# An attention tower on one core: the loop over pairs of head and layer written out, with constants in place of registers

**Profiler page.** The page is one execution under the profiler, slowest core; times in us unless marked ns, Lnnn a source line. Parts: engine busy times, 40 slices in busy tenths (PEclk is TensorE's granted clock), DMA queues, the critical chain, the costliest instruction groups (busy, mean ns, idle before and its releaser), DMA issues.

```text
span 791.8 us, 17078 instructions
## 1 busy us (share of the span) xinstructions
PE 767.9 (97%) x5035; PEld 653.5 (83%) x5035; DVE 601.4 (76%) x2251; ACT 439.4 (55%) x783; POOL 141.6 (18%) x275
## 2 busy tenths in 40 slices
PE   4899999999999999999999999999999999989998
PEld 3688888888888888888888888888888888867886
DVE  7978777777777777777777777777777778886896
ACT  2365555555555555555556555555555555556752
POOL 4132211111111111111111111111111108131000
PEclk9999999999999999999999999999999999999999
DMA  6210000000000000000000000000000000000000
GB/s 195 87 47 14 2 15 0 13 0 13 0 13 0 13 0 13 0 13 0 13 0 13 0 13 0 13 0 10 3 1 13 0 0 1 1 1 1 15 20 20
DMA packets 14694, 11.49 MB, mean 15 GB/s; under 512 B 1648, under 2 KB 12464, under 8 KB 14512
## 3 DMA queue, kind: packets, MB, share of 16 engines
q1 hardware_dynamic: 14432, 10.71, 4.4%
q10 hardware_dynamic: 240, 0.52, 0.2%
HBM read 7.02 MB, written 1.05 MB: 10 GB/s over the span
## 4 chain that ended last, share of the span: by engine, by line
PE 89%; DVE 9%; issue 1%; POOL 1%; ACT 0%; DMA 0%; SPq 0%; DVEq 0%
PE bank L369 27%; PE bank L398 9%; PE bank L382 8%; PE bank L358 7%; PE bank L356 7%; PE bank L357 7%; PE bank L390 3%; PE bank L416 2%; PE bank L583 2%; PE bank L584 2%; PE bank L407 2%; PE bank L409 2%; PE bank L408 2%; PE bank L585 2%; PE bank L427 1%; DVE stats L854 1%
## 5 line engine op out<-in xcount | busy, mean ns | idle before, releaser
L369 PEld LDWEIGHTS bank<-val,prob 128*128 128x128 f32 x2048 | 257.9, 191 | 14.1 <-ACT prob L642 0.3
L848 DVE CUSTOM_DVE_ANT_0 bank<-bank,key_mask 128x512 f32<-128x512 f32 x256 | 173.9, 709 | 119.3 <-PE bank L382 119.0
L369 PE MATMUL bank<-val,prob 128*128 128x129 f32 x2048 | 259.3, 275 | 0.0
L642 ACT ACTIVATE prob<-bank,key_bias 128x512 f32<-128x512 f32 x256 | 175.9, 687 | 103.7 <-PE bank L358 94.6
L382 PE MATMUL bank<-zh,th 128*128 128x512 f32 x256 | 117.0, 487 | 1.5 <-ACT th L681 0.8
L356 PE MATMUL bank<-th,zh 128*128 128x512 f32 x256 | 108.8, 425 | 0.0
L681 ACT ACTIVATE th<-bank,some_key 128x512 fp32r<-128x512 f32 x64 | 44.0, 688 | 111.5 <-PE bank L409 111.5
L358 PE MATMUL bank<-th,zl 128*128 128x512 f32 x256 | 101.0, 395 | 0.0
L357 PE MATMUL bank<-tl,zh 128*128 128x512 f32 x256 | 100.6, 393 | 0.0
L1139 POOL TENSOR_TENSOR veps<-mv,eps_in 128x4 f32<-128x4 f32 x64 | 13.0, 203 | 461.4 <-DVE mv L859 461.4
L398 PE MATMUL bank<-wvo,zT 128*128 128x128 f32 x512 | 76.0, 293 | 1.2 <-ACT zT L660 1.2
(11 more groups left out here) (163 smaller groups left out, 1043.0 us busy)
## 6 DMA issues: line engine op xcount, KB each, us to landing
X<-X SPq DMA_DIRECT2D x4, 768.0 KB, 3.8
mask_b<-in_mask_BS_i SPq DMA_DIRECT2D x1, 1024.0 KB, 4.5
w_raw<-in_L_tok_Wq SPq DMA_DIRECT2D x16, 64.0 KB
w_raw<-in_L_tok_Wk SPq DMA_DIRECT2D x16, 64.0 KB
w_raw<-in_L_tok_Wv SPq DMA_DIRECT2D x16, 64.0 KB
w_raw<-in_L_tok_Wo SPq DMA_DIRECT2D x16, 64.0 KB
out_h<-acc_out SPq DMA_DIRECT2D x16, 64.0 KB, 1.5
ids_b<-in_x ACTq DMA_DIRECT2D x1, 256.0 KB, 3.4
```

Source lines behind the costliest of these rows:

```text
L369: mm = pe.matmul(OB[c // 2][:, c % 2, :], prob[kc][:, c * P:(c + 1) * P], val[b][:, kc, :], start=(kc == 0 and c % 2 == 0), stop=(kc == NC ...
L642: act.activation(prob[kc][:, :], SC[kc % 2][:, :], ACT.Exp, bias=key_bias[:, b * NC + kc:b * NC + kc + 1]).then_inc(exp_done, 1)
L848: dve.tensor_tensor_reduce(out=sa, in0=sa, in1=key_mask[:, b, :], scale=1.0, scalar=-3e38, op0=ALU.add, op1=ALU.max, accum_out=mcol[:, c:c ...
```

**Old kernel.**

- median of 3 runs: 794.37 us (793.99 to 794.63)
- span of the profiled execution: 791.8 us
- instructions in the trace: 17078
- PE matmul busy: 767.9 us (97%)
- PE weight load busy: 653.5 us (83%)
- DVE busy: 601.4 us (76%)
- ACT busy: 439.4 us (55%)
- POOL busy: 141.6 us (18%)
- chain that ended last: PE 89%, DVE 9%, issue 1%, POOL 1%
- granted TensorE clock: at least 9 tenths in all 40 slices

**Task.**

```python
def run_head(hp):
    wq, bq_, wk, bk_, wv, bv_, wo, bo_, g, b = hp
    x = enc_input
    for l in range(L):
        xn = _layernorm(x, g[l], b[l])
        q = xn @ wq[l] + bq_[l]
        k = xn @ wk[l] + bk_[l]
        v = xn @ wv[l] + bv_[l]
        scores = jnp.einsum('bqd,bkd->bqk', q, k) * scale
        scores = jnp.where(mask3 == 0, NEG_INF, scores)
        a = jax.nn.softmax(scores, axis=-1)
        o = jnp.einsum('bqk,bkd->bqd', a, v) @ wo[l] + bo_[l]
        x = x + o
    return x
heads = jax.vmap(run_head)((Wq, bq, Wk, bk, Wv, bv, Wo, bo, ln_scale, ln_bias))
h = _layernorm(heads.mean(0), final_scale, final_bias)
h = h + attn(_layernorm(h))   # one plain attention without weights
h = h + ffn(_layernorm(h))    # 16 experts, each token to one of them, with a capacity
```

**Change tried.**

`run_steps` no longer makes a hardware loop: pairs -1 to 15 are one Python loop, so every step is written out on every engine. Since g is then always an integer, each `wait_ge` has a constant, the addresses of weights, norm scales and biases are constants, and `apart` no longer emits its increment (`isinstance(n, int)` holds).

```diff
         def run_steps(step):
 
             def run(eng):
-                for g in (-1, 0):
+                for g in range(-1, NG):
                     for j in range(B):
                         step(g, j)
-                with eng.Fori(1, NG - 1) as g:
-                    for j in range(B):
-                        step(g, j)
-                for j in range(B):
-                    step(NG - 1, j)
                 step(NG, 0)
             return run
...
-                    sp.dma_start(w_raw[:, k, :], v[bass.ds(i, 1), :, :].rearrange("o a b -> a (o b)")).then_inc(ld_w, 16)
-                sp.dma_start(bo_row[:, :], bo.rearrange("h l d -> (h l) d")[bass.ds(i, 1), :]).then_inc(ld_w, 16)
+                    sp.dma_start(w_raw[:, k, :], v[i, :, :]).then_inc(ld_w, 16)
+                sp.dma_start(bo_row[:, :], bo.rearrange("h l d -> (h l) d")[i:i + 1, :]).then_inc(ld_w, 16)
...
-                pool.tensor_copy(lncol[:, 0:1], cols[:, bass.ds(ROW_LNS + gw, 1)])
-                pool.tensor_copy(lncol[:, 1:2], cols[:, bass.ds(ROW_LNB + gw, 1)]).then_inc(lncol_ready, 1)
+                pool.tensor_copy(lncol[:, 0:1], cols[:, ROW_LNS + gw:ROW_LNS + gw + 1])
+                pool.tensor_copy(lncol[:, 1:2], cols[:, ROW_LNB + gw:ROW_LNB + gw + 1]).then_inc(lncol_ready, 1)
...
-                pool.tensor_copy(bias3[:, :], cols[:, 0:3 * NG].rearrange("p (k g) -> p g k", k=3)[:, bass.ds(gw, 1), :]
-                                 .rearrange("p o k -> p (o k)")).then_inc(bias3_ready, 1)
+                pool.tensor_copy(bias3[:, :], cols[:, 0:3 * NG].rearrange("p (k g) -> p g k", k=3)[:, gw, :]).then_inc(bias3_ready, 1)
```

**Estimate beforehand.** The prediction took TensorE's matmuls to bound the loop, busy 41.04 of 41.04 us a pair. It forecast 794.37 less 0.4 (fourteen pairs at 0.03 us), 794.0 us, with a range of 791.5 to 796.5 us.

**After the run.** Change in run time: -0.55%.

| | before | after |
|---|---|---|
| median | 794.34 us (793.99 to 794.63, 4 runs) | 790.19 us (789.60 to 790.27, 4 runs) |
| ratio of after to before | | 0.9945 (95% interval 0.9931 to 0.9959) |
| span of the profiled execution | 791.8 us | 788.2 us |
| instructions in the trace | 17078 | 14617 |
| TensorE matmul busy | 767.9 us | 763.6 us |

The kernel is 0.55% faster.

A forecast was written before the change was run, and what follows sets the result against it.

The forecast's parts named there:

- its own trial of the change: Pair 0, taken as written out with constants: 40.95 us, against 40.98 us each for the next five pairs in the loop.
- The gain of 0.4 us: Whole kernel: fourteen pairs at 0.03 us less each, taking 794.37 to 794.0 us.
- this term: Fourth rough score's wait behind the row maxima: 0.61 us for its matmul pair in both kinds of code, not shortened.
- gap at the loop's edge: TensorE at j = 0: first matmul starts at 324.27 right behind its forerunner, so no gap there.
- The place where a faster VectorE would win: TensorE's fourth rough score behind the row maxima, the one wait that stays in a step; at most about 784 us.
- The bound of 10.8 us: All waits of the fourth rough score, 56 cases: the most a faster VectorE could win, giving about 784 us.
- The rival to the slower side: TensorE's instruction fetch falls behind once a pair by about 0.3 us: 4 us, 798.5 us; chance of slower 0.15.

The follow-up runs named there:

- the run in which no wait was left: Kernel after the change, with VectorE's five spare increments a step put back ahead of the waits; 785.07 us, ratio to before 0.9880.

**Why the prediction was wrong.**

**The main cause of the measured outcome.** The gain comes from VectorE's spare increments between the wait for a rough score and the row maximum behind it, which the change drops along with the loop. (They do not only stand between two waits: four of the five in a step follow the wait for a rough score, so they stand between that wait and its maximum.) With those increments alone put back into the kernel after, everything else staying constant and written out, the time was 794.64 us, that of before (ratio 0.9998, 0.9988 to 1.0008). With one increment a step, between the wait and the second maximum, it was 793.83 us. With VectorE alone written out and all other engines left in their loops it was 790.80 us, and with VectorE alone left in the loop 794.68 us.

**How 0.06 us a step reaches the end.** TensorE bounds the loop, and it has one wait in a step that isn't hidden: the fourth rough score may overwrite its bank only when the second row maximum is done. With the increment, the wait of each maximum was an instruction of its own and the maximum started 0.147 us after it; without, the second maximum carried its wait and stood right behind the first. The second maximum then ended 0.062 us sooner after the weight load of the first rough score (2.005 against 2.067 us on average), and the fourth rough score's weights were loaded 0.114 us after that end before and 0.115 us after the change. So they came 0.323 us behind the third's and not 0.384 us: 0.061 us in each of 56 steps, 3.4 us.

Another 0.7 us lie in the same steps, in small differences between the weight loads right behind the fourth rough score, 0.05 us a pair. Against the kernel after they are 0.6 to 0.9 us in every run whose fourth rough score came later, and 0.2 us with VectorE alone written out; but the run in which no wait was left has 0.4 us of them too. I have no mechanism for them. A further 0.2 us lie in one step of the last pair. There the first maximum comes 1.2 us behind its weight load in the two traces in which VectorE has its loop and 0.97 to 1.01 us in the others, so this goes with VectorE's loop and not with the increments; why stays open. Together it is 4.3 us between the first and the last rough score in the two traces, against 4.15 us measured. That putting back the increments took back the whole 4.2 us is in part chance: its trace also has 0.64 us more in a lead-in step that holds no increment yet.

**The step that failed: which pair is written out.** The prediction held that the kernel before had its own trial of the change, a pair 0 that is written out and runs from 78.42 to 119.37 us, and so does the heading of the rows that it reads. It isn't pair 0. That stretch is pair 1, the first of the loop, so a looped pair was compared with looped pairs, 40.95 against 40.98 us. The gain of 0.4 us in all that the prediction made of this 0.03 us is no effect of the change, and that it points the right way is chance. The chain of the kernel before has what would have told this:

```profile
71.92 0.55 PE bank L382 x2
...
81.81 0.61 PE bank L382 x2
...
93.08 0.67 PE bank L427 x6
```

L427 is the first fold of the next pair's weights, which belongs to j = 1. The last of these folds starts at 626 us and belongs to pair 14, and 13 pairs of 41 us ahead of it is the one at 93.08: so the step from 88.39 is (1, 1) and the one from 78.42 is (1, 0). The written-out steps lie before it. In the written-out step (0, 3) the third and fourth rough score together took 0.55 us, and from the loop's first step on 0.61 us. Read rightly, this is the change's gain in the kernel before: 0.06 us in 56 steps, 3.4 us, about 791 us. The prediction said of the row at 81.81 that both kinds of code show 0.61 us, and from that it said that dropping the increments ahead of the maxima doesn't shorten the wait. So this term stood in its sum at nothing, where it is 3.4 us. The two traces and the runs show the opposite: 0.55 us in the kernel after, and 0.61 us again with the increments put back.

**What was right.** TensorE bounds the loop (a pair is 40.70 us of 40.70 us busy after the change as well, at the full granted clock). There is no gap at the loop's edge: writing out four engines with VectorE left in its loop changed nothing. The place where a faster VectorE would win was named, the fourth rough score behind the maxima, and so was the change's part in it; it was then argued away. The bound of 10.8 us for all those waits together (it is of the stretch from 60 to 700 us; the whole span has 12.9 us in 60 cases) wasn't exceeded: 4.2 us came of it with the change, and 9.4 us (794.46 to 785.07 us) in the run with the increments ahead of the waits.

**The rival to the slower side.** It was that a stream with no repeats is fetched throughout and that TensorE's fetch falls behind once in every pair. The first half came true: the instruction queue moved 41 packets and 0.67 MB where it was 11 and 0.18 MB, and in the trace after one of its packets starts every 12 to 27 us from 43 to 772 us, where the trace before has none between 114 and 661 us. The second half did not: over the 56 steps that stood in the loop, no distance between two neighbouring weight loads of TensorE, averaged over the steps of the same j, grew by more than 0.002 us. More code cost nothing here.

**The separate wait instruction.** The first maximum, with two waits, has one of them as a separate record 0.105 us ahead of it in the kernel after. The Trainium skill's page "Perfetto Trace Analysis", section "Identifying Dependency Chains", says that instructions which wait on several engines may get EventSemaphore instructions inserted ahead of them. This case's trace agrees. The same page of the Trainium skill, section "DVE / Act Engine Instruction", has an instruction of VectorE or ScalarE sit in a hardware wait queue until its semaphores are satisfied; by its section "Sequencer-only Instruction", one that only the sequencer handles is waited for and executed before the sequencer fetches the next. This agrees with the records: 0.147 us from a separate wait to the maximum, and a start 0.109 us sooner against its matmul (0.543 in place of 0.652) once the last wait is carried by the maximum itself.

**What to carry to other kernels.**

Where an engine waits for another and its result is waited for in turn by the bounding engine, let the wait ride on the working instruction: put no increment between the two, and where there are two waits, see to it that the one that ends early is the separate instruction, so that the late one is left to the work. The records of the trace show which instruction carries which wait. Before a stretch of the trace is taken as a control for a change, settle by a marker (here the fold that belongs to j = 1) which iteration it is; a control that agrees to 0.03 us with what it is compared with may agree because it is the same code. A gain of 0.06 us in a step is worth looking for where a step repeats 56 times on the bounding engine.

**What the runs showed that I had not expected.**

- Five increments more in a step made the kernel faster: 785.07 us with them ahead of the waits, 790.19 us with none, 794.64 us with them behind the waits. Only their place differs between the first and the last.
- Which of two waits stands on the separate instruction matters: with `sa_ready` there the first maximum started 0.652 us behind the weight load of its rough score, with `inj_ready` there 0.543 us. In 56 steps this was 5.1 us. An increment between the two waits brought it about; writing the two waits in the other order was not tried.
- Whether the increments could be dropped with the loop kept was not tried. So it is not shown what the waits of the maxima would cost on registers alone. Other register waits of the loop, with no increment behind them, ride on their working instructions in the trace before; and with constants the increments alone bring the gap back from 0.323 to 0.384 us.
